# Same product widths in all items of a chunked delta-rule kernel, with zero columns where there are no queries

## The diff under test

The items without queries get the layout of the others: the products L1251, L1264 and L1284 have the 48 (or 24) columns of the items with queries, the extra ones being zero, and the stores and loads of `gq` and ScalarE's copies grow with them. The state products of these items take both heads of a half (64 columns) where they took one (32); only the block of the own head is read from PSUM, for which the state's place in PSUM is now columns 0 to 31 and 96 to 127 in all items. The output products stay as they were, in items with queries alone, with their place in PSUM moved by one block.

```diff
--- before.py
+++ after.py
@@ -704,6 +704,11 @@
     psD, psC, psP, psY, psM = ps("psD", 2), ps("psC", 1), ps("psP", 1), ps("psY", 2), ps("psM", 2)
     psL = [psC[:, 0:512], psY[:, 0:512], psD[:, 0:512], psD[:, 512:1024]]
 
+    states = psP[:, 0:4 * HD].rearrange("p (a v) -> p a v", v=HD)[:, 0:4:3]
+
+    def by_side(t):
+        return t.rearrange("p (a v) -> p a v", v=HD)
+
     dslot = psD[:].rearrange("p (a x) -> p a x", a=RGB)[:, :, 0:RB * LQ].rearrange("p a (r x) -> p a r x", r=RB)
     cslot = psC[:, 0:PU * (CH + SUB)].rearrange("p (u x) -> p u x", u=PU)
 
@@ -799,7 +804,7 @@
             def out_right(i, p, has_q):
                 j = i * NP + p
                 b = p % 2
-                w = PU * (RWQ if has_q else HD)
+                w = PU * RWQ
                 sp.wait_ge(tm_ready, j + 1 + 1)
                 settle(sp, passed_sp)
                 sp.dma_start(scratch["lv"][bass.ds(i, 1), :, p, :].rearrange("a p x -> p (a x)"),
@@ -820,7 +825,7 @@
 
             def load_maps(c, p, out_q):
                 jo = c * NP + p
-                w = PU * (RWQ if out_q else HD)
+                w = PU * RWQ
                 sp.wait_ge(m_full, 2 * jo + 1)
                 settle(sp, passed_sp)
                 sp.dma_start(ld2[:].rearrange("p u x -> p (u x)"), scratch["lv"][bass.ds(c, 1), :, p, :].rearrange("a p x -> p (a x)")).then_inc(maps_in, 16)
@@ -888,7 +893,7 @@
                 ins.then_inc(pool_setup, 1)
                 pool.wait_ge(pool_setup, n[0] + 1)
 
-            for t in (lqx, rr[1], vm, tl, rec, mb, ysb, scur, eye):
+            for t in (lqx, rr[1], vm, tl, rec, gq, mb, ysb, scur, eye):
                 link(pool.memset(t[:], 0.0))
             for t in (lmask, qmask, cmask):
                 link(pool.memset(t[:], 1.0))
@@ -946,21 +951,21 @@
                 if out_q and k == 0:
                     act.wait_ge(stored_o[b], ((i - 2 - NOQ) * (NP // 2) + (p - 1) // 2 + b) * 16 * HG + 1)
                 if out_q and k % OB == OB - 1:
-                    done = act.activation(osb[:, b, k - OB + 1:k + 1].rearrange("p u x -> p (u x)"), psP[:, 2 * HD:(OB + 1) * 2 * HD], ACT.Copy)
+                    done = act.activation(osb[:, b, k - OB + 1:k + 1].rearrange("p u x -> p (u x)"), psP[:, 2 * 2 * HD:(OB + 2) * 2 * HD], ACT.Copy)
                     if k == PU - 1:
                         done.then_inc(o_ready, 1)
                 if p or k < PU - 1:
-                    act.activation(scur[:, (k + 1) % 2], psP[:, 0:2 * HD], ACT.Copy).then_inc(s_done, 1)
+                    act.activation(by_side(scur[:, (k + 1) % 2]), states, ACT.Copy).then_inc(s_done, 1)
                     return
 
                 act.wait_ge(saved, i - 2 + 1)
-                act.activation(save_in[:], psP[:, 0:2 * HD], ACT.Copy)
+                act.activation(by_side(save_in[:]), states, ACT.Copy)
                 act.activation(scur[:, (k + 1) % 2], save[:, 0], ACT.Copy).then_inc(s_done, 1)
                 act.wait_ge(s_done, jb * PU + k + 1 + 2)
                 act.sem_inc(swapped, 1)
 
             def body(i, has_q, make, solve, out, out_q, next_q):
-                yw = RWQ if out_q else HD
+                yw = RWQ
 
                 def exponents(i, p):
                     j = i * NP + p
@@ -1071,8 +1076,9 @@
         @block.vector
         def _(dve):
             dve.wait_ge(setup, 1 + 1)
-            dve.tensor_copy(psP[:, 0:2 * HD], scur[:, 0]).then_inc(states_made, 1)
-            dve.memset(psP[:, 2 * HD:512], 0.0).then_inc(states_made, 1)
+            dve.memset(psP[:], 0.0).then_inc(states_made, 1)
+            dve.wait_ge(states_made, 1 + 1)
+            dve.tensor_copy(states, by_side(scur[:, 0])).then_inc(states_made, 1)
             dve.wait_ge(states_made, 2 + 1)
             for s, credit in ((src_free, 2), (exps, 1), (lanes_free, 3), (aq_free, 1), (rows_ready, 1), (s_done, 1), (m_read, 1),
                               (stored_o[1], 16 * HG)):
@@ -1141,7 +1147,7 @@
 
                 ch.link(dve.tensor_tensor(gam[:].unsqueeze(2), gfirst, gsec, ALU.mult))
                 dve.wait_ge(store1[b], pair(i, p) * 16 * STORES1 + 1)
-                w = RWQ if has_q else HD
+                w = RWQ
                 gqv = gq[:, b, 0:PU * w].rearrange("p (u x) -> p u x", x=w)
                 if has_q:
                     dve.tensor_tensor(gqv[:, :, HD:HD + SUB], qv[:, :, 0:SUB], f9[:, :, 0, 1:SUB1], ALU.mult)
@@ -1225,15 +1231,20 @@
                     settle(pe, passed_pe)
                 pe.wait_ge(s_done, jb * PU + k + 1 + 1)
                 settle(pe, passed_pe)
-                for x, w, m0 in ((0, HD, 0),) + (((2 * HD * (k % OB + 1), CH, HD),) if out_q else ()):
+                for h, side in enumerate(sides):
+                    rows, a = slice(side.start, side.start + HD), h // 2
+                    v = slice(a * HD, (a + 1) * HD) if out_q else slice(0, 2 * HD)
+                    last = nc.tensor.matmul(psP[rows, 2 * HD * a + v.start:2 * HD * a + v.stop], mb[side, k, a, 0:HD],
+                                            scur[side, k % 2, v], start=True, stop=True)
+                if out_q:
                     for h, side in enumerate(sides):
-                        y = x + h // 2 * HD
-                        last = nc.tensor.matmul(psP[side.start:side.start + w, y:y + HD], mb[side, k, h // 2, m0:m0 + w],
+                        y = 2 * HD * (k % OB + 2) + h // 2 * HD
+                        last = nc.tensor.matmul(psP[side.start:side.start + CH, y:y + HD], mb[side, k, h // 2, HD:RWQ],
                                                 scur[side, k % 2, h // 2 * HD:(h // 2 + 1) * HD], start=True, stop=True)
                 last.then_inc(s_full, 1)
 
             def body(i, has_q, make, solve, out, out_q, next_q):
-                yw = RWQ if out_q else HD
+                yw = RWQ
 
                 if solve or out:
                     pe.wait_ge(lanes_free, lanes_before(i) + 3 + 1)
@@ -1245,8 +1256,8 @@
 
                     def products(first, n):
                         for u in range(first, first + n):
-                            for ps, o, k, x, n in ((psD, u // RB * 512 + u % RB * LQ, 0, 0, LQ if has_q else MI),
-                                                   (psC, u * (CH + SUB), 1, LQ, CH + SUB if has_q else CH)):
+                            for ps, o, k, x, n in ((psD, u // RB * 512 + u % RB * LQ, 0, 0, LQ),
+                                                   (psC, u * (CH + SUB), 1, LQ, CH + SUB)):
                                 for r in heads:
                                     last = nc.tensor.matmul(ps[r, o:o + n], rr[k][r, u], lqx[r, u, x:x + n],
                                                             start=True, stop=True)
```

## The computation

```python
def step(S, inp):
    qt, kt, vt, at, gft = inp
    bs1 = jnp.einsum('bhk,bhkv->bhv', kt, S)
    S1 = S + at[..., :, None] * bs1[..., None, :]
    S2 = jnp.exp(gft)[..., None] * S1
    bs2 = jnp.einsum('bhk,bhkv->bhv', kt, S2)
    S3 = S2 + at[..., :, None] * bs2[..., None, :] + kt[..., :, None] * vt[..., None, :]
    o = jnp.einsum('bhk,bhkv->bhv', qt, S3)
    return (S3, o)
...
z = jnp.zeros_like(o)
out3 = jnp.stack([z, z, o], axis=2).reshape(B, 3 * N, H, HD)
out = out3[:, -N:]
...
x = x + attention(layernorm(x)) + fp8_dense(layernorm(x))
```

## Where the time went without the edit

| what | value |
|---|---|
| median of 3 runs | 4348.65 us (4342.12 to 4349.02) |
| profiled execution, its time / its span | 4342.98 us / 4341.3 us |
| busy PE / PEld / DVE / ACT / POOL | 83% / 60% / 56% / 43% / 15% |
| mean granted TensorE clock | 0.742 |

### Its profile

How to read it: one execution, slowest core, us unless ns; L and a number is a source line. 1 busy time by engine, 2 the same in 40 slices (tenths; PEclk the granted TensorE clock), 3 DMA queues, 4 the chain that set the end, 5 groups by cost and what they waited for, 6 DMA issues and landing times. The chain is left out here.

```text
span 4341.3 us, 219423 instructions
## 1 busy us (share of the span) xinstructions
PE 3607.5 (83%) x96292; PEld 2609.7 (60%) x96308; DVE 2425.9 (56%) x4281; ACT 1869.7 (43%) x4641; POOL 648.1 (15%) x325
## 2 busy tenths in 40 slices
PE   5999489999235999999999999888888888877868
PEld 2444134444135877877778778776676677766633
DVE  3555443543487765755757667576685776740014
ACT  3666254554223343343343443454454444533334
POOL 3666444645300000000000000000000000000000
PEclk9899789999555555555555555798898998976768
DMA  2333422332343533434435444455464554522223
GB/s 77 115 114 111 146 71 89 120 108 100 122 144 120 173 133 129 173 131 155 152 125 175 136 144 158 151 182 163 148 199 153 189 168 156 183 91 79 79 78 99
DMA packets 338393, 579.62 MB, mean 134 GB/s; under 512 B 95555, under 2 KB 181487, under 8 KB 338085
## 3 DMA queue, kind: packets, MB, share of 16 engines
q1 hardware_dynamic: 333321, 569.85, 39.9%
q10 hardware_dynamic: 4796, 6.71, 0.4%
HBM read 274.12 MB, written 268.79 MB: 125 GB/s over the span
## 5 line engine op out<-in xcount | busy, mean ns | idle before, releaser
L1231 PE MATMUL c_psP<-c_scur,c_mb 64*32 64x32 f32 (+1 forms) x24832 | 936.1, 216 | 230.9 <-ACT c_scur L953 149.9
L953 ACT ACTIVATE c_scur<-c_psP 128x64 f32<-128x64 f32 x2047 | 453.9, 222 | 1374.5 <-PE c_psP L1231 1339.1
L1231 PEld LDWEIGHTS c_psP<-c_scur,c_mb 64*32 64x32 f32 (+1 forms) x24832 | 682.0, 121 | 374.0 <-issue 270.7
L1251 PE MATMUL c_psD<-c_lqx,c_rr 32*32 32x32 f32 (+1 forms) x16384 | 510.6, 233 | 187.1 <-DVEq L1136 174.8
L1284 PEld LDWEIGHTS c_psM<-c_ysb,c_ld 32*64 32x64 f32 x16384 | 479.4, 185 | 131.4 <-issue 69.1
L1251 PEld LDWEIGHTS c_psD<-c_lqx,c_rr 32*32 32x32 f32 x16384 | 390.9, 131 | 241.1 <-issue 199.4
L1284 PE MATMUL c_psM<-c_ysb,c_ld 32*64 32x32 f32 (+1 forms) x16384 | 524.5, 266 | 0.0
L1251 PE MATMUL c_psC<-c_lqx,c_r 32*32 32x16 f32 (+1 forms) x16384 | 472.8, 203 | 27.0 <-issue 26.9
L933 POOL COPY c_save<-c_save 128x64 f32<-128x64 f32 x34 | 11.6, 342 | 2945.5 <-ACTq L960 2942.7
L1251 PEld LDWEIGHTS c_psC<-c_lqx,c_r 32*32 32x32 f32 x16384 | 424.1, 137 | 29.1 <-issue 29.0
L785 DVE TENSOR_TENSOR c_tmp<-c_tl 128x120 f32<-128x120 f32 (+14 forms) x480 | 408.2, 850 | 56.2 <-DVE c_rec L1155 42.1
(11 more groups left out here) (263 smaller groups left out, 5476.1 us busy)
## 6 DMA issues: line engine op xcount, KB each, us to landing
lv_scr<-c_lv SPq DMA_DIRECT2D x128, 512.0 KB, 5.8
c_ld<-lv_scr SPq DMA_DIRECT2D x128, 512.0 KB, 3.7
rec_scr<-c_rec SPq DMA_DIRECT2D x128, 384.0 KB, 4.0
c_rc<-rec_scr SPq DMA_DIRECT2D x128, 384.0 KB, 3.7
c_src<-src_scr SPq DMA_DIRECT2D x64, 656.0 KB, 6.3
c_src<-src_scr SPq DMA_DIRECT2D x64, 528.0 KB, 5.7
c_tt<-c_ttr SPq DMA_DIRECT2D x128, 256.0 KB, 2.7
gq_scr<-c_gq SPq DMA_DIRECT2D x64, 384.0 KB, 7.4
```

Of the source, the lines that this page charges most:

```text
L953: act.activation(scur[:, (k + 1) % 2], psP[:, 0:2 * HD], ACT.Copy).then_inc(s_done, 1)
L1231: last = nc.tensor.matmul(psP[side.start:side.start + w, y:y + HD], mb[side, k, h // 2, m0:m0 + w], scur[side, k % 2, h // 2 * HD:(h // 2 ...
L1251: last = nc.tensor.matmul(ps[r, o:o + n], rr[k][r, u], lqx[r, u, x:x + n], start=True, stop=True)
```

## Measured

Change in run time: -3.5%.

The kernel takes 4193.01 us (median of 4 runs, 4179.86 to 4195.03) against 4345.39 us for the kernel before, measured beside it: ratio 0.9647, 95% interval 0.962 to 0.9675. That is 152 us less, where 192 were forecast. The profiled execution's span is 4192.4 us.

What follows compares the result with a forecast made beforehand. TensorE was taken to set the time in items without queries, at nearly always 1.2 GHz. Passes falling from 22.0 to 19.0 us save 64 x 3.0 = 192 us: 4348.65 less 192 is about 4155 us, range 4075 to 4280.

Steps and rivals of the forecast that it cites:

- the granted clock: Items without queries: activity that keeps the later items' clock up (0.91) was expected to raise theirs from 0.53.
- the later items' product widths would bring their clock: 64 passes without queries: given the later passes' column count, with 64 state columns instead of 32, their clock should rise.
- The strongest way to a slower kernel: Passes without queries: clock stays at 1.2 GHz, 13,312 more columns a pass cost 2.7 us each, 4520 us; slower 0.16.
- The length of a pass: Passes without queries: 18.0 us after removing output products, plus 1 us for state products and waits, 19.0 us.
- The start: Passes without queries: a pass was taken to cost a later pass, 21.4 us, before output records were removed.
- The balance: Passes without queries: output records, a sixth of 784, taken off (21.4 x 0.84 = 18.0 us), then 1 us added.
- one length for all 64 passes: Items without queries: each of the 64 passes was to save 3.0 us, 192 us in all.

## Review

### Why the prediction was right, and which terms were off

**The main cause, as forecast: the granted clock.** Before, the eight turns that advance items without queries ran at a mean clock of 0.54 (the last two at 0.55), nearly always 1.2 GHz, with TensorE busy 92% of them. After, the first six run at 0.97 and the last two at 0.91, mostly 2.4 GHz. The eight turns fell from 1407.85 to 1259.46 us, and these 148.4 us are all of the saving (the spans differ by 148.9). That the clock is the cause and not a companion is shown by the old kernel with nothing but useless products added there: two of 128 columns a chunk raised the clock to 0.94 and made it 115 us faster (4232.09 us, ratio 0.9728), the useful products unchanged in shape and place, a state product's record taking 200 ns instead of 242. Why a doubled clock shortens a record by no more than that is left open. The windows view of the first six and the last two of the eight turns, before and after:

```profile
1388.14:2429.65 1041.51, 963.14 (x31975) 825.43 (x31979) 659.78 (x1182) 414.49 (x1329) 6.22 (x18) 0.54 0.43 147
2429.65:2795.99 366.34, 336.85 (x10804) 287.56 (x10808) 248.87 (x493) 147.00 (x479) 2.41 (x6) 0.55 0.45 151
...
1389.73:2316.62 926.89, 817.18 (x31973) 647.97 (x31972) 659.93 (x1181) 438.14 (x1329) 7.34 (x18) 0.97 0.52 178
2316.62:2649.19 332.57, 288.42 (x10820) 228.51 (x10823) 248.32 (x492) 154.75 (x479) 1.74 (x7) 0.91 0.52 172
```

**Where in a turn the clock is lost and regained.** This the forecast did not have. One turn of each kernel, cut where the clock changes, with the waits at the turn's beginning from the timeline of TensorE, before and then after:

```profile
1700.90:1714.60 13.70, 10.45 (x126) 8.93 (x124) 3.21 (x9) 7.11 (x11) 0.00 (x0) 1.00 0.42 144
1714.60:1875.00 160.40, 150.30 (x5208) 128.63 (x5209) 106.83 (x188) 62.83 (x212) 1.07 (x3) 0.50 0.42 146
...
1712.50 0.32 PE L1231 MATMUL c_psP<-c_scur,c_mb 64*32 64x32 f32 x8 [1.30 <-ACT c_tl L1048]
...
1716.00 0.43 PE L1231 MATMUL c_psP<-c_scur,c_mb 64*32 64x32 f32 x8 [2.39 <-ACT c_scur L953]
```

```profile
1677.60:1684.40 6.80, 4.39 (x138) 3.62 (x140) 5.64 (x14) 2.47 (x9) 0.00 (x0) 0.50 0.05 20
1684.40:1831.20 146.80, 130.66 (x5192) 103.65 (x5192) 104.42 (x183) 70.59 (x212) 1.47 (x3) 1.00 0.53 186
...
1675.41 0.41 PE L1237 MATMUL c_psP<-c_scur,c_mb 64*32 64x64 f32 x8 [1.30 <-ACT c_tl L1053]
...
1680.01 0.64 PE L1237 MATMUL c_psP<-c_scur,c_mb 64*32 64x64 f32 x8 [3.39 <-ACT c_scur L958]
```

In both kernels the clock falls at the turn's beginning, where TensorE waits (1.30 and 2.39 us before, 1.30 and 3.39 after). After, it is back at 1.00 when 6.80 us have passed and stays there; before, it stays at 0.50 for 160.40 us, through the passes, until the 128x128 transposes at the turn's end. So what the wider products bring in this turn is the clock's return, not the absence of the waits.

**That the later items' product widths would bring their clock: right, but it takes both parts.** The zero columns alone gave a clock of 0.72 in the first six turns and 4312.98 us, the 64-column state products alone 0.63 and 4401.08 us. Taking the wider state products back out of the changed kernel, which is less work, cost 120 us.

**The strongest way to a slower kernel: it did not come, but the mechanism is real.** It was that the clock stays low and the added columns are paid at 1.2 GHz. With the 64-column state products alone the clock stayed mostly low, and the kernel became 1.3% slower than before (ratio 1.0133, 1.0079 to 1.0187).

**The length of a pass (an eighth of a turn): 19.0 us forecast, 19.3 measured in the first six turns, by luck, out of two errors that cancel.** The forecast started from a later pass at 21.4 us, took a sixth off for its output products (3.4 us) and added 1.0 us for wider state products and waits: 2.4 us less on balance.
- The start was too high. With TensorE's products those of a later pass, output products included, a pass without queries took 20.4 us (163.2 us a turn, at a clock of 0.95). A later turn of the same kernel took 176.3 us at 0.89; how these 13.1 us divide between the clock and the later items' own steps on the other engines was not tried. (The forecast counted records in 600 us, which hold no whole number of turns, and found 22.0 us a pass without queries and 21.4 with them; by whole turns of the kernel before they are 21.7, from 1041.51 us for six turns, and 22.0, from 704.17 us for four.)
- The balance was too large. Output products out and wider state products in is worth 1.1 us a pass, not 2.4 (163.2 against 154.5 us a turn). A share of the records is no share of the time where the records differ in what they cost: in the changed kernel one comes every 926.89 us / 31973 = 29.0 ns, with the output products and narrow state products every 979.18 / 38145 = 25.7 ns.

**The term that was mis-sized for the end: one length for all 64 passes.** 64 passes of 19.0 us were forecast, 1216 us; they took 1259.46. Of these 43.5 us the first six turns make 14.9 (926.89 against 6 x 152), the last two 28.6 (332.57 against 2 x 152): these advance items without queries while they make the first items with them, and took 166.3 us each after (at a clock of 0.91) and 183.2 before, against 154.5 and 173.6. They should have had a row of their own. So the saving was 148 us in the trace instead of 192, and the time 4193 us instead of 4155.

### What to carry to other kernels

Read the granted clock stage by stage beside TensorE's busy share: a stage of small products can be busy 92% of the time and run at half the clock nearly throughout. Look for the place where the clock falls, and whether it comes back. There, useless columns on products that must run anyhow can pay for themselves; but try the dose, since the same kernel with a part of it was slower than with none (64-column state products alone, +1.3%) or gained a fifth of the whole (zero columns alone, -0.8%). Size what an added or removed product costs by a run or a row at the clock that it will have, not by its share of the records.

### What the runs showed of the hardware that was not expected

- A busy TensorE is not a fast one: with the zero columns alone its records lay without a gap at 0.50 (10.00 of 10 us busy, 310 records), and at 1.00 there were gaps and 440 records (9.51 us busy).
- After a short wait the clock can stay low for a whole turn: in the turn shown of the kernel before it fell where TensorE waited 1.30 and 2.39 us, and stayed at 0.50 for 160.40 us, though TensorE was busy 150.30 of them.
- The number of columns a pass, the measure by which the clock was expected to rise, does not put the runs in order: 30,720 with the extra products gave a clock of 0.94, 31,744 with the zero columns alone 0.72. What the chip weighs is left open.
- Products with results of zero raise the clock too: adding all-zero output products to the kernel with the zero columns alone took it from 0.72 to 0.95 and made the kernel 54 us faster (4258.65 against 4312.98 us).
